# A fused graph-attention and mixture-of-experts kernel: expert tiles ordered in three parts, results added while tiles run, the first tile prepared in the last graph group, and the last tokens' steps moved to VectorE

## The chip, the cores and the metric

One core of a Trainium2 chip runs the whole program. The metric is device time of one launch in microseconds (us). A core has five engines with instruction streams of their own: PE (TensorE, matmuls and transposes), DVE (VectorE), ACT (ScalarE), POOL (GpSimd) and SP (SyncE, which here only issues DMAs). They meet at semaphores only. An engine runs its stream in order, so a wait holds everything queued behind it on that engine.

## The reference

```python
x = x + relu(softmax(mask(leaky(left_i + right_j), adj)) @ layernorm(x))   # 4096 nodes, 128 wide
xt = layernorm(x)                                     # then a router picks 2 of 8 experts per token
probs = softmax(xt @ Wr + br); top_p, top_idx = top_k(probs, 2); weights = top_p / top_p.sum()
xe = layernorm(xt)[None] * ln_g[:, None] + ln_b[:, None]
h = gelu(einsum('end,edh->enh', xe, W1) + b1)         # 8 experts, 128 -> 512
y = einsum('enh,ehd->end', h, W2) + b2                # 512 -> 128
x = x + sum over the two chosen experts of weights * y
```

The kernel computes only the two chosen experts of each token: it writes every token's normalised row twice into a DRAM buffer sorted by expert (`routed_rows`), runs tiles of 256 rows, and writes each tile's rows back to the slot of their token (`results`, two copies of 4096 rows).

## The kernel before

**Graph phase.** Eight groups (`group(g)`) of 512 target nodes. In each, PE runs 32 blocks: `add_up(g, b)` adds 128 source nodes (L1160), `turn` transposes the adjacency mask (L1144), DVE makes the weights of a block (L986) up to 4 blocks ahead. While group g runs, the other engines do the "post" work of group g-1 in fixed slots between blocks: sums saved (`save_sums`), relu, added to x, two layer norms (`post_moments`, POOL's `pow`), router logits, softmax, top 2, ranks, and slots in `routed_rows` (`post_slots`, `post_slots_out`). POOL then scatters the rows by indirect DMA (`scatter(g, i)`, L436, two per call, 8 per group). The post work of group 7 has no later group, so it runs between the first expert tiles.

**Tile phase.** `NT` = 39 tiles, enough for any split over the experts. A table in SBUF gives each tile's expert and its first row. It is made in two parts: the first `EARLY` = 16 tiles are full tiles out of the tokens of groups 0 to 5, their table is ready in group 7 (`early_table`, DVE). The rest is known only when group 7's tokens have slots (`count_last` to `fill_last`, DVE, before its steps 7 to 11). `table_ok` counts the two parts.

Each engine runs `steps(engine, body, before)`: for k = 0 to 38 first the calls in `before[k]`, then `body(k)`. In step k:

- SP (`rows_in`) loads the 256 rows of tile k (L345), up to four tiles ahead of `info`. Before steps 12, 13 and 14 it writes padding rows behind the experts' last tokens (`pads`, L329), and before step 16 `all_rows_out` waits for the pads, for `table_ok` 2 and for all 64 scatters (`scattered`).
- PE transposes the rows of tile k+2 (`rows_T`, L1236), runs `up` of tile k+1 (12 matmuls, L1248) and `down` of tile k (16 records, L1259).
- ACT runs `gelu` of tile k (L682), `turn_out` of tile k+2 (L674) and `gate` of tile k-1 (L689).
- DVE runs `info` of tile k (L1035, L1036), `out_y` of tile k-1 (L1044), and `fetch_w1` and `low_part` of tile k+2 (L1022, L1023, L1028). `rows_T` of tile k+3 waits for that `low_part`.
- POOL (`send`) writes the 256 gated rows of tile k to `results` by two indirect DMAs (L519), after `carry_wait` (L425).

POOL's order at the seam is `scatter(6, 0)`, `scatter(6, 1)`, `last_power(0)` (which waits for DVE's `post_moments(7, 0)`, L482), `scatter(6, 2)`, `scatter(6, 3)`, then `send(0)` and so on, with `second_power` before `send(2)`, half of group 7's scatters (`last_rows`) before `send(5)` and the other half (`last_rows_too`) before `send(6)`.

PSUM: `up` of tile k uses banks 0 and 1 for even k, 2 and 3 for odd k. Banks 0 and 1 also hold the sums of the graph phase, so PE waits for `save_sums(7)` before the first tile.

**End.** When all sends have landed SP loads `results` in four pieces of 8 token columns, each two DMAs of 512 KB (L353). DVE adds the two copies (L1079) and x (L1080), SP stores (L357).

Of the kernel before, what the change touches and what calls it, by code (L numbers as in the profile page):

```python
# [29 lines left out]
P = 128  # L30
N = 4096
# [29 lines left out]
EARLY = 16  # L61

# [38 lines left out]
def build(nc, x, adj, context, W_common, w_left, b_left, w_right, b_right,  # L101
          Wr, br, ln_g, ln_b, W1, b1, W2, b2, out):
    ctx = ExitStack()
    with ctx:
# [26 lines left out]
        ident = sb("ident", [P, P])  # L131
        ones = sb("ones", [P, P])
# [43 lines left out]
        ntile = sb("tiles_per_expert", [P, 4, E])  # L176
        ntile_i = sb("tiles_per_expert_int", [P, 2, E], I32)
        kk = sb("tile_numbers", [P, NT])
        cmp = sb("tile_past_expert", [P, 2, E, NT])
# [7 lines left out]
        taken = sb("tiles_taken_early", [P, 3, E + 1])  # L187
# [11 lines left out]
        res = ring[:].rearrange("p a b c -> p (a b c)").rearrange("p (k t d) -> p k t d", k=2, t=T)  # L199
# [30 lines left out]
        w1_there, last_var, last_bias = sem("w1_there"), sem("last_var"), sem("last_bias")  # L230
# [6 lines left out]
        res_ld, summed, stored = [sem(f"results_loaded{k}") for k in range(4)], sem("summed"), sem("stored")  # L237
# [17 lines left out]
        def steps(engine, body, before):  # L255

            for k in range(EARLY):
                for serve in before.get(k, ()):  # L260
                    serve()
                body(k // UNROLL, k % UNROLL)
            for serve in before.get(EARLY, ()):
                serve()
            with engine.Fori(EARLY // UNROLL, LAST) as h:
                for q in range(UNROLL):
                    body(h, q)
            for q in range(NT - UNROLL * LAST):
                body(LAST, q)
# [12 lines left out]
        def _(sp):  # L282
# [58 lines left out]
            def rows_in(h, q):  # L341
                if not (isinstance(h, int) and UNROLL * h + q < XS):
# [4 lines left out]
            steps(sp, rows_in, {12: (lambda: pads(0, 3),), 13: (lambda: pads(3, 6),), 14: (lambda: pads(6, E),),  # L347
                                EARLY: (all_rows_out,)})
            for q in range(UNROLL):
                sp.wait_ge(sent[q], 32 * ((NT - q + UNROLL - 1) // UNROLL))  # L350
            for k in range(4):
                for o in range(2):
                    sp.dma_start(res[:, o, 8 * k:8 * k + 8],  # L353
                                 results[o * N:(o + 1) * N].rearrange("(p t) d -> p t d", p=P)[:, 8 * k:8 * k + 8]).then_inc(res_ld[k], 16)
            for k in range(4):
                sp.wait_ge(summed, k + 1)
                sp.dma_start(out_v[:, 8 * k // IT:(8 * k + 8) // IT], by_group(res[:, 0, 8 * k:8 * k + 8])).then_inc(stored, 16)  # L357
            sp.wait_ge(stored, 16 * 4)

        @block.gpsimd  # L360
        def _(pool):
# [14 lines left out]
            for t, pattern, base, mult in ((iota8[:], [[1, E]], 0, 0), (region0[:], [[REGION, E]], 0, 0), (carry[:], [[REGION, E]], 0, 0),  # L376
# [5 lines left out]
                           allow_small_or_imprecise_dtypes=True).then_inc(consts, 1)  # L382

# [116 lines left out]
            ROWS_AT = 5  # L500
# [20 lines left out]

            steps(pool, send, {2: (second_power,), ROWS_AT: (last_rows,), ROWS_AT + 1: (last_rows_too,)})

        @block.scalar
        def _(act):
# [51 lines left out]
            def post_norm(g, last=False):  # L577
                if last:
                    act.wait_ge(last_bias, 1)
                else:  # L580
                    act.wait_ge(norm_ok, 4 * g + 2)
# [9 lines left out]
            def post_tokens(g, last=False):  # L591
                if last:
                    act.wait_ge(last_bias, 2)
                else:
                    act.wait_ge(norm_ok, 4 * g + 4)
# [31 lines left out]

            def ln_columns():
# [38 lines left out]
            save_sums(G - 1)  # L667
# [8 lines left out]
            def gelu(h, q):  # L676
# [4 lines left out]
                for j in range(HB):  # L681
                    last = nc.scalar.activation(hT[:, q % 2, j], ps[:, psH + 2 * (q % 2) + j // 2, (j % 2) * TR:(j % 2 + 1) * TR],  # L682
# [12 lines left out]
            post_relu(G - 1)  # L695
            turn_out(0, 1)

            def step(h, q):
# [15 lines left out]
        def _(dve):  # L714
# [157 lines left out]
            def post_x(g):  # L872

                dve.wait_ge(relu_ok, g + 1)
                rows = slice(IT * g, IT * (g + 1))
                nc.vector.tensor_tensor(xt[:, rows], xt[:, rows], y1[:], ALU.add).then_inc(x_new, 1)

# [14 lines left out]
            def post_bias(g, k):  # L892
                m = [pm[:, k, n] for n in range(8)]
                dve.wait_ge(norm_ok, 4 * g + (2 * k + 2))
                nc.vector.tensor_tensor(m[7], m[5], m[6], ALU.mult).then_inc(last_bias, 1)

            def count_tiles(over):

                own(nc.vector.tensor_tensor(ntile[:, 0], carry[:], region0[:], ALU.subtract))
                own(nc.vector.tensor_scalar(ntile_i[:, 0], ntile[:, 0], float(over), None, ALU.add))  # L900
                own(nc.vector.tensor_scalar(ntile_i[:, 1], ntile_i[:, 0], TR.bit_length() - 1, None, ALU.logical_shift_right))
                own(nc.vector.tensor_copy(ntile[:, 1], ntile_i[:, 1]))

            def first_sums_of_tiles():

                own.mark(nc.vector.tensor_scalar(ntile[:, 2], ntile[:, 1], -float(TR), float(REGION), ALU.mult, ALU.add))
                own(nc.vector.tensor_copy(ntile[:, 3, 0:1], ntile[:, 1, 0:1]))
                sum_tiles(1, E // 2)

            def sum_tiles(e0, e1):  # L910
# [393 lines left out]
```

## Time and profile before

| | us |
|---|---|
| median of 3 runs | 483.33 (482.34 to 484.71) |
| the profiled execution: its time | 482.65 |
| its span, first to last instruction | 480.5 |
| graph phase ends on PE | 308.6 |
| first `down` starts | 316.3 |
| last `down` ends | 455.7 |
| last send landed, first load of results | 461.6 |

Engine busy shares of the span: PE 90%, DVE 70%, ACT 63%, POOL 50%. All times below are counted from the start of the span. A row of the timeline gives start, duration, engine, line, operation, tensors and count. In square brackets stands the idle time of the engine just before and what ended it. Merged rows give the sum of what they hold.

### The profile page before, as it was taken

How to read it: one execution, taken by the hardware profiler on the slowest of the kernel's cores; microseconds unless marked ns; L12 is line 12 of the kernel's file. 1: busy time of each engine (PE TensorE's matmuls, PEld its weight loads, DVE VectorE, ACT ScalarE, POOL GpSimd, SP SyncE). 2: the span in 40 equal slices, each digit the busy share in tenths (PEclk: the TensorE clock that was granted, in tenths of full speed). 3: DMA queues.
4: the chain of work that ended last, by engine and by line, in shares of the span. 5: the costliest groups of instructions: out<-in, count | busy, mean ns of one | idle time of the engine just before them, and what ended most of it. 6: DMA issues, size and time to landing. Idle time of an engine off the chain costs nothing.

```text
span 480.5 us, 11698 instructions
## 1 busy us (share of the span) xinstructions
PE 430.6 (90%) x3764; PEld 425.1 (88%) x3765; DVE 335.9 (70%) x1050; ACT 304.6 (63%) x597; POOL 238.6 (50%) x433
## 2 busy tenths in 40 slices
PE   2689999999999999999999999789799999999900
PEld 2589999999999999999999999789789999999800
DVE  1999888898877787788778788665675545454316
ACT  1269885666757757747847845276867777777600
POOL 3137114155255255356256257366678776766620
PEclk9779999999999999999999999999999999999965
DMA  7999999997995898895895812022253323222159
GB/s 246 399 386 324 326 358 299 334 368 276 321 299 184 284 351 288 281 300 172 260 325 174 261 68 56 18 68 54 62 162 107 93 74 85 73 81 74 40 183 363
DMA packets 60566, 101.84 MB, mean 212 GB/s; under 512 B 5216, under 2 KB 19200, under 8 KB 60512
## 3 DMA queue, kind: packets, MB, share of 16 engines
q1 hardware_dynamic: 54944, 91.08, 58.2%
q0 software_dynamic: 4848, 9.94, 6.3%
q8 instruction: 29, 0.48, 0.4%
q10 hardware_dynamic: 720, 0.13, 0.2%
q14 instruction: 25, 0.20, 0.1%
HBM read 87.67 MB, written 13.47 MB: 210 GB/s over the span
## 4 chain that ended last, share of the span: by engine, by line
PE 76%; DVE 6%; DMA 5%; SPq 4%; issue 3%; ACT 3%; POOL 1%; DVEq 1%; ACTq 0%; POOLq 0%
PE psum L1160 45%; PE psum L1259 11%; PE psum L1248 8%; PE psum L1144 6%; DMA wide<-in_L_gnn_context 2%; DMA adj_ring<-results 2%; PE psum L1175 1%; PE psum L1195 1%; PE psum L1236 1%; DVE products L763 1%; ACT hidden_T L682 1%; DVE p_buf L986 1%; SPq L328 1%; SPq L329 1%; DMA tile_rows<-routed_rows 1%
## 5 line engine op out<-in xcount | busy, mean ns | idle before, releaser
L1160 PE MATMUL psum<-x_norm_aug,p_buf 128*128 128x129 f32 x2048 | 247.2, 277 | 0.6 <-DVE p_buf L986 0.6
L1160 PEld LDWEIGHTS psum<-x_norm_aug,p_buf 128*128 128x128 f32 x2048 | 237.5, 193 | 1.1 <-DVE p_buf L986 0.8
L986 DVE SCALAR_TENSOR_TENSOR p_buf<-beta_row,right_weight,psum 128x512 f32<-128x512 f32 x256 | 186.4, 743 | 31.7 <-PE psum L1160 25.4
L535 ACT ACTIVATE mask_ring<-adj_ring 128x1024 uint8<-128x1024 f32 x126 | 124.2, 1044 | 3.7 <-DMA adj_ring<-in_adj 3.7
L519 POOL DMA_INDIRECT results<-y_out,tile_dest x78 | 77.2, 989 | 21.1 <-issue 17.8
L1259 PE MATMUL psum<-wide,hidden_T 128*128 x624 | 76.5, 276 | 5.5 <-ACT hidden_T L682 5.3
L1259 PEld LDWEIGHTS psum<-wide,hidden_T 128*128 128x128 f32 x624 | 72.8, 192 | 6.6 <-issue 6.6
L436 POOL DMA_INDIRECT routed_rows<-payload,slot x64 | 63.4, 991 | 19.0 <-issue 18.5
L682 ACT ACTIVATE hidden_T<-psum,ln_and_b_columns 128x256 f32<-128x256 f32 x156 | 61.3, 478 | 14.3 <-PE psum L1248 13.5
L1248 PE MATMUL psum<-tile_T_high,w_of_tile 128*128 128x256 f32 x312 | 64.8, 290 | 0.0
L425 POOL TENSOR_TENSOR held_pool<-held_pool 128x1 f32<-128x1 f32 x47 | 12.9, 275 | 78.6 <-DVE slot L864 61.4
L1248 PEld LDWEIGHTS psum<-tile_T_high,w_of_tile 128*128 128x128 f32 x312 | 50.5, 188 | 0.0
L1044 DVE TENSOR_TENSOR y_biased<-psum,b_row 128x256 f32<-128x256 f32 x39 | 16.6, 425 | 45.5 <-PE psum L1259 41.1
L583 ACT ACTIVATE y<-x_rows,post_mean_scratch 128x128 f32<-128x128 f32 x32 | 13.2, 482 | 51.1 <-POOL post_mean_scratch L405 50.2
L1248 PE MATMUL psum<-tile_T_low,w_of_tile 128*128 128x256 f32 x156 | 43.6, 279 | 0.0
L1144 PE MATMUL psum<-ident,mask_ring 128*128 128x128 f32 x256 | 39.7, 279 | 2.1 <-ACT mask_ring L535 1.9
L1144 PEld LDWEIGHTS psum<-ident,mask_ring 128*128 128x128 f32 x256 | 30.3, 144 | 3.1 <-ACT mask_ring L535 2.5
L689 ACT ACTIVATE y_out<-y_biased,tile_gate 128x128 f32<-128x128 f32 x78 | 27.2, 397 | 9.0 <-DVE y_biased L1044 8.8
L1248 PEld LDWEIGHTS psum<-tile_T_low,w_of_tile 128*128 128x128 f32 x156 | 29.4, 188 | 0.0
L1022 DVE CAST w_of_tile<-w_high 128x512 fp32r x39 | 17.0, 436 | 16.1 <-issue 14.4
L390 POOL TENSOR_TENSOR post_mean_scratch<-post_stats 128x4 f32<-128x4 f32 x14 | 2.8, 200 | 44.2 <-DVE hold L819 31.9
L674 ACT ACTIVATE tile_T_high<-psum 128x256 fp32r<-128x256 f32 x39 | 15.1, 387 | 11.0 <-PE psum L1236 11.0
(188 smaller groups left out, 420.4 us busy)
## 6 DMA issues: line engine op xcount, KB each, us to landing
adj_ring<-in_adj SPq DMA_DIRECT2D x64, 1024.0 KB, 7.8
tile_rows<-routed_rows SPq DMA_DIRECT2D x39, 130.0 KB, 2.2
wide<-in_L_gnn_context SPq DMA_DIRECT2D x8, 512.0 KB, 9.2
adj_ring<-results SPq DMA_DIRECT2D x8, 512.0 KB, 7.1
x_rows<-in_x SPq DMA_DIRECT2D x4, 512.0 KB, 12.5
wide<-in_L_ffn_W SPq DMA_DIRECT2D x1, 2048.0 KB, 16.0
out<-adj_ring SPq DMA_DIRECT2D x4, 512.0 KB, 4.6
results<-y_out,tile_dest POOLq DMA_INDIRECT x78
```

The lines of the kernel that those rows point to most:

```text
L436: pool.indirect_dma_start(out=routed_rows, out_offset=bass.IndirectOffsetOnAxis(ap=slot[:, i, k:k + 1], axis=0), in_=pay[:, i, k], in_offs ...
L519: pool.indirect_dma_start(out=results, out_offset=bass.IndirectOffsetOnAxis(ap=dq[:, q, a:a + 1], axis=0), in_=yo[:, q, a], in_offset=None ...
L535: last = nc.scalar.activation(mring[:, n % RING, at], ring[:, n % RING, at], ACT.Sign)
L682: last = nc.scalar.activation(hT[:, q % 2, j], ps[:, psH + 2 * (q % 2) + j // 2, (j % 2) * TR:(j % 2 + 1) * TR], ACT.Gelu, bias=b1c[:, bas ...
L689: last = nc.scalar.activation(yo[:, q, a], yb[:, q % 2, a], ACT.Copy, scale=gq[:, q, a:a + 1])
L986: nc.vector.scalar_tensor_tensor(pbuf[:, b % DEEP], beta_row[:, g % 2], wv[:, b:b + 1], turned_mask(b), ALU.max, ALU.mult).then_inc(masked, 1)
L1022: nc.vector.tensor_copy(w1e[:, q % 2, 0], w1_hi[:, bass.ds(e * H, H)])
L1044: nc.vector.tensor_tensor(yb[:, q % 2], ps[:, psY[q % 2], 0:2 * D].rearrange("p (a d) -> p a d", a=2), b2_row[:, bass.ds(e * D, D)].unsque ...
L1144: last = nc.tensor.transpose(ps[:, TURN + n % RING, i * P:(i + 1) * P], mring[:, n % RING, i].bitcast(FP32), ident[:])
L1160: last = nc.tensor.matmul(at, pbuf[:, b % DEEP, i * P:(i + 1) * P], xh[:, b], start=(b == 0 and i % 2 == 0), stop=(b == NB - 1), skip_grou ...
L1248: last = nc.tensor.matmul(at, w1e[:, q % 2, part, j * P:(j + 1) * P], rows[:, q % 2], start=(n == 0), stop=(n == 2))
L1259: last = nc.tensor.matmul(ps[:, psY[q % 2], a * D:(a + 1) * D], hT[:, q % 2, j, a * P:(a + 1) * P], w2[:, bass.ds(e * H + j * D, D)], star ...
```

## The change

- **Three parts.** The table's late part orders 16 sections instead of 8: what the first 16 tiles left of the tiles that groups 0 to 5 have opened, then the tiles that only groups 6 and 7 open. The tiles of groups 0 to 5 number at most 31, so `OPENED` = 32: after tile 31 the results of token columns 0 to 23 are complete.
- **Results added while tiles run.** `results` is handled in five pieces (`PIECES`: three of 8 columns, two of 4). SP loads the first three after its last `rows_in`, once tiles 0 to 31 are sent. DVE adds piece 0 before its steps 37 and 38. SP stores it and only then waits for all sends and loads the last two pieces.
- **First tile in the last group.** `rows_T(0, 0)` on PE and `fetch_w1(0, 0)` on DVE move behind block 29 of group 7. `up` swaps its bank pairs, so tile 0 doesn't wait for `save_sums(7)`. A one-column Gelu (`gelu_table`) in group 7 takes the table load.
- **Last tokens.** Relu, the norm and both token copies of group 7 move from ACT to DVE. The post steps are spread over DVE steps 1 to 10 and the table over 10 to 13. On POOL `second_power` moves from before step 2 to before step 1, and `ROWS_AT` goes from 5 to 10. SP's pads move by one step.
- **Table in group 7.** One instruction per block instead of chains (running sums by a triangle mask).

```diff
+OPENED = 32
+LATE = 2 * E
+        PIECES = ((0, 0, QT), (1, 0, QT), (2, 0, QT), (3, 0, QT // 2), (3, QT // 2, QT))   # QT = T // 4
 # SP
-            steps(sp, rows_in, {12: (lambda: pads(0, 3),), 13: (lambda: pads(3, 6),), 14: (lambda: pads(6, E),),
+            steps(sp, rows_in, {13: (lambda: pads(0, 3),), 14: (lambda: pads(3, 6),), 15: (lambda: pads(6, E),),
                                 EARLY: (all_rows_out,)})
+            for q in range(UNROLL):
+                sp.wait_ge(sent[q], 32 * (OPENED // UNROLL))
+            for n in range(3):
+                piece_in(n)
+            piece_out(0)
             for q in range(UNROLL):
                 sp.wait_ge(sent[q], 32 * ((NT - q + UNROLL - 1) // UNROLL))
...
+            for n in range(3, len(PIECES)):
+                piece_in(n)
+            for n in range(1, len(PIECES)):
+                piece_out(n)
 # POOL
-            ROWS_AT = 5
+            ROWS_AT = 10
-            steps(pool, send, {2: (second_power,), ROWS_AT: (last_rows,), ROWS_AT + 1: (last_rows_too,)})
+            steps(pool, send, {1: (second_power,), ROWS_AT: (last_rows,), ROWS_AT + 1: (last_rows_too,)})
 # ACT
+                    if g == G - 1 and c == 6:
+                        gelu_table()
-            save_sums(G - 1)
...
             turn_out(0, 0)
-            post_relu(G - 1)
+            save_sums(G - 1)
             turn_out(0, 1)
-            between = {2: (lambda: post_norm(G - 1, last=True),),
-                       3: (lambda: post_T(G - 1),),
-                      5: (lambda: post_exp(G - 1),),
-                      6: (lambda: post_tokens(G - 1, last=True),),
+            between = {5: (lambda: post_T(G - 1),),
+                      7: (lambda: post_exp(G - 1),),
 # DVE: 4 tensor_scalar of 128x128 each in last_relu, last_norm and last_tokens, one 128x512 copy in last_tokens_too
+                    if g == G - 1 and b == 29:
+                        first_w1()
             low_part(0, 0)
-            post_x(G - 1)
             fetch_w1(0, 1)
+            post_sums(G - 1)
             low_part(0, 1)
-            post_moments(G - 1, 0)
+            last_relu()
-            between = {2: (lambda: post_bias(G - 1, 0),), 3: (lambda: post_moments(G - 1, 1),),
-                      4: serve(22, 23), 5: (lambda: post_bias(G - 1, 1), *serve(25, 26, 27)), 6: serve(30, 31),
-                      7: (count_last,), 8: (first_sums_of_tiles,), 9: (sum_last,),
-                       10: (lambda: compare_tiles(NT - EARLY),), 11: (fill_last,)}
+            between = {1: (last_x,), 2: (lambda: post_moments(G - 1, 0),), 3: (lambda: post_bias(G - 1, 0), last_norm),
+                       4: (lambda: post_moments(G - 1, 1),), 6: (*serve(22, 23), lambda: post_bias(G - 1, 1)), 7: (last_tokens,),
+                       8: (*serve(25, 26, 27), last_tokens_too), 10: (*serve(30, 31), count_last),
+                       11: (late_counts,), 12: (compare_last,), 13: (sum_last, fill_last),
+                      NT - 2: (lambda: add_pair(0),), NT - 1: (lambda: add_rows(0),)}
             steps(dve, step, between)
             out_y(LAST, NT - UNROLL * LAST - 1)
+            for n in range(1, len(PIECES)):
+                add_pair(n)
+                add_rows(n)
 # PE
+                    if g == G - 1 and b == 29:
+                        rows_T(0, 0)
-                    at = ps[:, psH + 2 * (q % 2) + j // 2, (j % 2) * TR:(j % 2 + 1) * TR]
+                    at = ps[:, psH + 2 * ((q + 1) % 2) + j // 2, (j % 2) * TR:(j % 2 + 1) * TR]
-            pe.wait_ge(sums_free, 2 * G)
-            rows_T(0, 0)
             rows_T(0, 1)
             up(0, 0)
-            between = {3: (lambda: post_T(G - 1),), 4: (lambda: post_logits(G - 1),), 6: (lambda: post_ranks(G - 1),),
+            between = {4: (lambda: post_T(G - 1),), 5: (lambda: post_logits(G - 1),), 9: (lambda: post_ranks(G - 1),),
```

## Rows read from the trace of the kernel before

**Rows 1.** Busy time by stage: us, then PE, PEld, DVE, ACT, POOL, clock, DMA.

```profile
276.60:308.60 32.00, 31.36 (x281) 30.89 (x280) 26.29 (x87) 12.06 (x24) 15.84 (x34) 1.00 0.15 44
...
316.30:371.50 55.20, 49.83 (x423) 48.18 (x424) 33.40 (x148) 41.27 (x109) 39.63 (x52) 1.00 0.36 97
371.50:457.00 85.50, 84.08 (x736) 83.70 (x734) 40.14 (x143) 63.66 (x172) 59.75 (x79) 1.00 0.27 74
```

**Rows 2.** Chain that ended last, two `down` one tile apart: start, us.

```profile
445.13 1.78 PE psum L1259 x16
...
448.55 1.78 PE psum L1259 x16
```

**Rows 3.** Timeline, seam between graph and tiles: PE and one ACT row.

```profile
309.24 0.41 PE L1236 MATMUL psum<-ident,tile_rows 128*128 128x128 f32 x2 [0.68 <-ACT graph_sums L568]
...
311.38 0.41 PE L1236 MATMUL psum<-ident,tile_rows 128*128 128x128 f32 x2 [1.73 <-DVE tile_T_low L1028]
...
313.32 1.28 ACT L682 ACT_TABLE_LOAD   x1 [1.11 <-PE psum L1248]
...
316.34 2.05 PE L1259 MATMUL psum<-wide,hidden_T 128*128 x16 [1.19 <-ACT hidden_T L682]
```

**Rows 4.** Timeline of DVE: start of `info` in two steps, one apart.

```profile
363.40 0.18 DVE L1035 CAST tile_dest<-tile_rows 128x2 uint32<-128x2 f32 x1
...
366.17 0.18 DVE L1035 CAST tile_dest<-tile_rows 128x2 uint32<-128x2 f32 x1
```

**Rows 5.** Groups by line and shape: a DVE tensor_scalar of 128x128.

```profile
L749 DVE TENSOR_SCALAR x_norm_aug<-x_rows,mean_scratch 128x128 f32<-128x128 f32 x8 | 2.7, 343 | 0.0
```

**Rows 6.** Timeline of DVE: start of `post_moments(7, 0)`.

```profile
313.11 0.29 DVE L815 BATCH_NORM_STATS2 post_stats<-x_rows 128x6 f32<-128x128 f32 x1
```

**Rows 7.** Timeline of POOL, from `last_power(0)` to a late `send`.

```profile
315.14 1.24 POOL L482 TENSOR_TENSOR post_mean_scratch<-post_mean_scratch,minus_half 128x4 f32<-128x4 f32 x1 [2.18 <-DVE post_mean_scratch L890]
...
321.23 0.21 POOL L425 TENSOR_TENSOR held_pool<-held_pool 128x1 f32<-128x1 f32 x1
...
342.25 0.21 POOL L445 COPY payload<-dest 128x8 f32<-128x8 f32 x1
...
347.99 0.24 POOL L425 TENSOR_TENSOR held_pool<-held_pool 128x1 f32<-128x1 f32 x1
...
350.96 0.98 POOL L436 DMA_INDIRECT routed_rows<-payload,slot  x1 [0.30 <-issue]
...
354.79 0.97 POOL L436 DMA_INDIRECT routed_rows<-payload,slot  x1 [0.30 <-issue]
...
369.42 0.24 POOL L425 TENSOR_TENSOR held_pool<-held_pool 128x1 f32<-128x1 f32 x1
...
372.10 0.21 POOL L425 TENSOR_TENSOR held_pool<-held_pool 128x1 f32<-128x1 f32 x1
```

**Rows 8.** Timeline of SP's DMA issues: pads and the loads behind them.

```profile
348.19 2.93 SPq L329 DMA_DIRECT2D routed_rows<-padding  x3
351.91 0.40 SPq L345 DMA_DIRECT2D tile_rows<-routed_rows  x1
...
357.37 0.40 SPq L345 DMA_DIRECT2D tile_rows<-routed_rows  x1
```

**Rows 9.** A row load in the chain, and PE's transposes of tile 16.

```profile
360.81 3.76 DMA tile_rows<-routed_rows
...
371.51 0.38 PE L1236 MATMUL psum<-ident,tile_rows 128*128 128x128 f32 x2
```

**Rows 10.** The end: last send's landing (chain), first and last add.

```profile
459.19 2.24 DMA results<-y_out,tile_dest
...
466.85 1.23 DVE L1079 TENSOR_TENSOR adj_ring<-adj_ring 128x1024 f32<-128x1024 f32 x1 [10.55 <-DMA adj_ring<-results]
...
476.09 1.23 DVE L1080 TENSOR_TENSOR adj_ring<-adj_ring,x_rows 128x1024 f32<-128x1024 f32 x1
```

**Rows 11.** Timeline of POOL: an indirect DMA beside DVE's casts.

```profile
362.76 1.23 POOL L519 DMA_INDIRECT results<-y_out,tile_dest  x1 [0.30 <-issue]
```

More of the change, by code:

```diff
@@ L268, in steps @@
             for q in range(NT - UNROLL * LAST):
+                for serve in before.get(UNROLL * LAST + q, ()):
+                    serve()
                 body(LAST, q)
@@ L900, in count_tiles @@
[L900 to L908, printed above, removed]
@@ new lines, in count_tiles, with shift_tiles, tiles_to, up_to @@
+                own.mark(nc.vector.tensor_scalar(tiles_i[:, 0], rows_of[:], float(over), None, ALU.add))
+            def shift_tiles():
+                own.wait()
+                own.mark(nc.vector.tensor_scalar(tiles_i[:, 1], tiles_i[:, 0], TR.bit_length() - 1, None, ALU.logical_shift_right))
+            def tiles_to(to):
+                own.wait()
+                own.mark(nc.vector.tensor_copy(to, tiles_i[:, 1]))
+            def up_to(each, n):
+                own.wait()
+                own.mark(nc.vector.tensor_tensor(sums_upto[:, 0:n, 0:n], each.unsqueeze(1).broadcast_to([P, n, n]), upto[:, 0:n, 0:n], ALU.mult))
@@ new lines, in sum_up_to, with skip_of_early, early_left @@
+            def sum_up_to(to, n):
+                own.wait()
+                own.mark(nc.vector.tensor_reduce(to, sums_upto[:, 0:n, 0:n], AX_X, ALU.add))
+            def skip_of_early():
+                own.wait()
+                own.mark(nc.vector.tensor_scalar(full[:, 2], full[:, 0], -float(TR), float(REGION), ALU.mult, ALU.add))
+            def early_left():
+                own.wait()
+                own.mark(nc.vector.tensor_tensor(taken[:, 0], full[:, 0], full[:, 1], ALU.subtract))
@@ new lines, in early_left_too, with take_early, cmp_of, compare_tiles @@
+            def early_left_too():
+                own.wait()
+                own.mark(nc.vector.tensor_scalar(taken[:, 1], taken[:, 0], float(EARLY), None, ALU.add))
+            def take_early():
+                own.wait()
+                own.mark(nc.vector.scalar_tensor_tensor(bounds[:, 0:E], taken[:, 1], 0.0, full[:, 0], ALU.max, ALU.min))
+            def cmp_of(k, m, n):
+                return cmp[:, k, 0:m * n].rearrange("p (e n) -> p e n", e=m)
+            def compare_tiles(ends, m, n):
+                own.wait()
+                own.mark(nc.vector.tensor_tensor(cmp_of(0, m, n), kk[:, 0:n].unsqueeze(1).broadcast_to([P, m, n]),
+                                                 ends.unsqueeze(2).broadcast_to([P, m, n]), ALU.is_ge))
@@ L1006, in sum_last, with compare_last @@
+            def compare_last():
+                compare_tiles(past[:], LATE, NT - EARLY)
+                compare_skips(counts[:, 1], LATE, NT - EARLY)
             def sum_last():
-                sum_tiles(E // 2, E)
-                own(nc.vector.scalar_tensor_tensor(ntile[:, 2], taken[:, 1, 0:E], float(TR), ntile[:, 2], ALU.mult, ALU.add))
+                sum_compared(LATE, NT - EARLY)
+                own.wait()
+                own.mark(nc.vector.scalar_tensor_tensor(tab[:, 3, 0:NT - EARLY], cmp_of(0, LATE, NT - EARLY)[:, E - 1], -float(E),
+                                                        tab[:, 0, 0:NT - EARLY], ALU.mult, ALU.add))
@@ L1010, in fill_last @@
             def fill_last():
-                fill_table(EARLY, NT - EARLY)
-                nc.vector.scalar_tensor_tensor(table[:, 1, EARLY:NT], taken[:, 0, 0:1].broadcast_to([P, NT - EARLY]), float(TR),
-                                               tab[:, 2, 0:NT - EARLY], ALU.mult, ALU.add).then_inc(table_ok, 1)
+                fill_table(EARLY, NT - EARLY, 3)
+                own.wait()
+                nc.vector.tensor_scalar(table[:, 1, EARLY:NT], tab[:, 2, 0:NT - EARLY], starts[:, 0:1], None, ALU.add).then_inc(table_ok, 1)
```

219 lines of the change are left out of this document (135 added, 84 removed).

## The prediction, made before the changed kernel was run

> **What bounds the kernel now.** I read the busy time by stage first. From 371.5 to 457.0 PE works 84.08 of 85.5 us: the late tiles are bound by PE. From 316.3 to 371.5 it works 49.83 of 55.2, so 5.4 us lie idle among the first 14 tiles [rows 1]. The chain of waits gives the pace: two `down` one tile apart start 3.42 us apart, and each lasts 1.78 [rows 2]. The timeline of the seam shows 7.8 us between PE's last graph matmul (308.56, which is 309.24 less the 0.68 of waiting) and the first `down` at 316.34 [rows 3]. Last comes the end: the last send's landing at 461.43, loads issued at once, the first add at 466.85, the last over at 477.31 [rows 10], the span's end at 480.5. In those 19 us PE does nothing.
>
> So there is idle time in three places: at the seam, in tiles 0 to 13, at the end. The question for the first two is what holds tile 16, because its rows can't be loaded before all 64 scatters have landed. In the kernel before, PE reaches the transposes of tile 16 at 371.51 [rows 9] without a wait. Whatever the change gains ahead of that is kept only if the scatters move forward with it.
>
> **The seam.** Tile 0's transposes and its weights go into block 29 of group 7, so after the last graph matmul comes 0.28 of delay for those transposes and then tile 1's transposes: at about 308.85 in place of 311.38 [rows 3], 2.5 us earlier. DVE's fetch costs nothing on the path, since DVE waits for PE's ranks in front of block 30; without that cover it would be at most DVE's step of 2.77 [rows 4]. The wait for the saved sums (0.68) and tile 0's turn through ACT and DVE (the rest of the 2.14 between the two transposes) lie in that 2.5. The table load of 1.28 goes to ACT's idle time in group 7. First `down`: 316.34 - 2.5 - 1.28 = 312.55, that is 3.8 us earlier. The early table's spreading I cost at nothing: PE worked 31.36 of the last group's 32.0 us [rows 1], so 0.6 is the bound of its gain.
>
> **The first 16 tiles.** DVE's own step takes 2.77 us (info to info) [rows 4] against PE's 3.42, so 0.65 per step is free for other work. New on DVE are 12 tensor_scalar of 128x128; the nearest row has 0.34 for one [rows 5], so 4.1 in all, plus one 128x512 copy (0.34 to 1.4, one such row to four) and wider table steps (368 elements for 184). The table's cost I bound between the old one and twice it, about 5 to 8 us over three steps; I take 6. Most of this is paid by free time, and the old waits of DVE on PE's logits and ranks go. What exceeds the free time stops PE; I reckon 3 to 5 us in steps 3 to 13, about what is lost now. All of this decides only if tile 16 doesn't.
>
> **Tile 16: POOL's chain.** `post_moments(7, 0)` moves from before DVE's step 0 to before step 2. Behind its result POOL's queue holds `last_power(0)`, four scatters of group 6, `send(0)`, `second_power`, `send(1)` to `send(9)`, four scatters of group 7, `send(10)` and the last four. Five more sends than before now stand ahead of group 7's scatters. Step by step:
>
> - The first `down` ends at 312.55 + 1.78 = 314.3. DVE's `out_y(0)`, `fetch_w1(3)` and `low_part(3)` take 2.0 of its 2.77: 316.4. The moments take 2.03 until POOL starts on them (313.11 [rows 6] to 315.14): 318.4, 3.3 us later than before although the tiles start earlier.
> - `last_power(0)` 1.24; four scatters from 316.38 to 321.23, 4.85; one send 2.68 (369.42 to 372.10); `second_power` 1.24: 10.0, so 328.4. Its input is ready by then, after DVE's step 4.
> - Nine sends at 2.68: 24.1, so 352.5. Four scatters of group 7 with their preparation, 342.25 to 347.99: 5.74. The send between, 347.99 to 350.96: 2.97. From there to the start of the last scatter, 350.96 to 354.79: 3.83 [rows 7]. That gives 365.1.
> - Landing 2.24 [rows 10]: 367.3. Then SP's load of tile 16, 3.76 by the row of such a load in the chain [rows 9]: 371.1.
>
> So PE gets tile 16 at 371.1 where it had it at 371.51. The lower bound is 370, with a load at the page's median of 2.2. The upper bound is 374: `send(9)` waits for `gate(9)`, and DVE's step 10 (slots and counts, about 2 us) can hold that up to 2.5 us beyond POOL's own time. I take a little under half of this, 372.1: 0.6 us later than before.
>
> A second gate stands close behind. The pads now wait for DVE's step 10, at about 350, and SP needs 3.72 us from the first pads to the next load (348.19 to 351.91) and 5.46 from that load to the next one (351.91 to 357.37) [rows 8]. Loads 13, 14 and 15 then go out near 354, 359.5 and 363, PE waits at tile 13 and 14, and tile 16 couldn't come before 369 even if POOL were faster. So the gain of 3.8 at the seam is eaten: in place of busy waiting in tiles 0 to 13, PE stands at tiles 13 to 16.
>
> From tile 16 on nothing of the pace changes, 3.42 per tile; the order of the parts changes which rows are read, not how many.
>
> **The end.** Three loads (3 MB) go out after the last row load, some 18 us before the last send lands. They run beside the last tiles, and the first piece's adds sit in DVE's steps 37 and 38, which have no fetch; their 2.5 us are hidden. If piece 0 were late, `out_y(36)` would be behind it, at a cost of its lateness less the 1.5 us of slack that `down` of the last tile has. Pieces 1 and 2 need 4 x 1.25 = 5 us of DVE after the last `out_y` at 456.3, done at 461.3, when the last send lands at 461.43. What is left: 1 MB of loads from 461.6. Before, the first 1 MB had landed at 466.85 with more queued behind; I take the same for the last piece. Its two adds are half as long, 0.64 each: 468.15. From the last add's end to the span's end it was 480.5 - 477.31 = 3.2: 471.4. That is 9.1 us less. Bounds: 9.7 less if the halves land sooner and the last store, half as large, is faster; 6.0 less if the 1 MB of stores of pieces 1 and 2 stands before the last load (at most 3.1 us: the 6 MB of the old end in its 18.9).
>
> **Sum.** 0.6 - 9.1 = -8.5. The profiled execution took 482.65, so 474.15; the median of the runs lies 0.68 above that execution, so 474.8. With the bounds of tile 16 (-1.5 to +2.5) and of the end (-9.7 to -6.0) the forecast runs from 472.1 to 479.8.
>
> **Rivals.**
> 1. The seam's gain is kept: POOL's sends run ahead and the pads' loads overlap. For it: the old kernel's scatters were done some 10 us before tile 16. Against it: the sum above has no idle time in it from 318.4 on, it is made of instructions alone. Price: -3.8 - 9.1, so 470.4.
> 2. The end gives less: the three loads beside the last tiles slow the sends, or the first adds come late, and about half of the 9.1 is lost: 479.4. For it: sends and loads share the DMA engines. Against: the DMA share of the last tiles is 0.27 [rows 1], and the last send is issued after the three loads have landed.
> 3. Slower than before: DVE holds POOL. One indirect DMA that started beside DVE's casts took 1.23 in place of 0.97 [rows 11], 0.26 more. POOL's chain to tile 16 has 34 of them. If each were held by as much, 8.8 us go onto tile 16 and the whole gain is gone, 483.6; from 0.32 each it is slower by over 0.5%. Against: the casts are there already, and its neighbours took 0.97 and 0.98 [rows 7]. What DVE adds is 13 instructions of this kind, at most 13 x 0.26 = 3.4: 478.2.
> 4. The change doesn't do what it says: `table_ok` 2, now made at DVE's step 13, comes last at tile 16. It is reckoned at 364 to 367, so it hides behind the scatters; if the wide table steps cost twice what I take, it is 373 and the time 477.
>
> The Trainium skill (SBUF — State Buffer, section "SBUF: two separate sides") says that VectorE and GpSimd share a port pair as an exclusive lock, that copies and tensor_scalars in a two-port mode hold it for the whole instruction, and that GpSimd then can't write the descriptors of its DMAs; it tells of a DMA of 620 ns that took 3100 ns so. By that rule each of the 13 added instructions could cost 2.5 us, 32 us in all, and the change would lose. The row beside it shows 0.26, a tenth, so I leave rival 3 at a small chance.
>
> **How the numbers follow.** Forecast 0.62; rival 1 0.10; rival 2 0.10; rival 3 0.10, of which 0.04 end above 485.7 and 0.02 within 0.5%; rival 4 0.08. The measurement can tell about 0.5%, 2.4 us. All but rival 3's upper part and a part of rival 2 lie below 480.9: faster 0.89, same 0.06, slower 0.05. The range leaves out rival 1's far end and rival 3's upper part: 471.0 to 480.0.
>
> **What would show it.** First `down` near 312.6 and no table load between tiles. POOL without idle time from 318 to 365. PE waiting for row loads at tiles 13 to 16, 5 to 9 us in all, and tile 16's transposes between 370 and 374. The last send's landing within 2 us of 462. After it four loads, and an end 9 to 10 us later. I am wrong if PE passes tile 16 before 369, if POOL idles in its chain, or if the stretch behind the last send is longer than 12 us.

## The result, and the profile after

The changed kernel takes 476.47 us (median of 4 runs, 475.25 to 477.2) beside 483.02 of the kernel before in the same set, so the medians lie 6.6 us apart. The ratio measured for the set is 0.9844 (95% interval 0.9826 to 0.9863), which would be 7.5 us. The forecast was 474.8, its range 471.0 to 480.0. The profiled execution took 475.25, its span 473.5; it is the fastest of the four.

Busy time by stage (stretch; sum, then PE, PEld, DVE, ACT, POOL, granted clock, DMA share, GB/s), cut near the same events as [rows 1]: last graph group, tiles up to the transposes of tile 16, late tiles. The second row begins 2 us after the first `down`; PE doesn't idle in those 2 us.

```profile
276.00:307.80 31.80, 31.80 (x291) 31.79 (x291) 27.95 (x88) 14.43 (x27) 16.54 (x35) 1.00 0.18 55
313.60:370.36 56.76, 48.18 (x409) 47.23 (x406) 38.37 (x164) 36.51 (x95) 42.34 (x55) 0.97 0.33 91
370.36:454.00 83.64, 83.49 (x719) 83.31 (x720) 40.36 (x141) 62.02 (x167) 55.05 (x73) 0.98 0.38 115
```

The middle stage has 8.6 us in which PE does nothing, 3.2 more than before. The gain at the seam sits there.

The seam on the timeline: tile 1's transposes, the first `down`, and the table load, now in group 7. They answer to [rows 3].

```profile
298.73 1.28 ACT L664 ACT_TABLE_LOAD   x1
...
307.89 0.38 PE L1326 MATMUL psum<-ident,tile_rows 128*128 128x128 f32 x2
...
311.57 2.05 PE L1385 MATMUL psum<-wide,hidden_T 128*128 x16 [0.23 <-ACT hidden_T L721]
```

PE goes from the last graph matmul into tile 1 with no wait, and the first `down` starts 4.77 us earlier than before. About 0.7 of that was there before the seam (308.56 then, 307.89 now): PE was busy in all of the last group's 31.8 us.

POOL's chain on the timeline, from the moments to the last scatter of group 7; it answers to [rows 7].

```profile
317.58 1.04 POOL L522 TENSOR_TENSOR post_mean_scratch<-post_mean_scratch,minus_half 128x4 f32<-128x4 f32 x1 [5.40 <-DVE post_mean_scratch L957]
...
326.92 1.04 POOL L522 TENSOR_TENSOR post_mean_scratch<-post_mean_scratch,minus_half 128x4 f32<-128x4 f32 x1 [0.62 <-issue]
...
352.90 1.07 POOL L476 DMA_INDIRECT routed_rows<-payload,slot  x1 [0.15 <-POOL held_pool L465]
...
364.55 0.97 POOL L476 DMA_INDIRECT routed_rows<-payload,slot  x1 [0.31 <-issue]
```

Then PE's waits for row loads on the timeline: tiles 13, 14 and 16.

```profile
353.26 0.69 PE L1326 MATMUL psum<-ident,tile_rows 128*128 128x128 f32 x2 [2.86 <-DMA tile_rows<-routed_rows]
...
358.46 0.44 PE L1326 MATMUL psum<-ident,tile_rows 128*128 128x128 f32 x2 [0.27 <-DMA tile_rows<-routed_rows]
...
370.36 0.69 PE L1326 MATMUL psum<-ident,tile_rows 128*128 128x128 f32 x2 [4.63 <-DMA tile_rows<-routed_rows]
```

The chain of waits around the third: the last scatter lands, tile 16's rows are loaded, PE takes them, `up`, `down`.

```profile
364.55 2.33 DMA routed_rows<-payload,slot
...
368.04 2.28 DMA tile_rows<-routed_rows
...
371.05 2.45 PE psum L1340 x12
373.50 1.78 PE psum L1385 x16
...
375.50 1.42 PE psum L1340 x12
```

Here `up` takes 2.45 us, and one tile later 1.42. The windows (the clock is the number ahead of the DMA share) say why:

```profile
371.00:372.00 1.00, 1.00 (x7) 1.00 (x6) 0.43 (x3) 0.85 (x3) 0.02 (x1) 0.50 0.43 118
...
373.00:374.00 1.00, 1.00 (x9) 1.00 (x9) 0.00 (x0) 0.29 (x1) 0.70 (x2) 0.89 0.03 2
```

PE stood still for 4.63 us, and the granted clock after it is 0.50, 1.2 GHz in place of 2.4. The first `up` behind the wait pays 1.03 us, and the transposes ahead of it 0.31 (0.69 in place of 0.38). From the transposes of tile 16 to the next `down` it takes 3.14 us. In the kernel before, this stretch took 1.80, from 371.51 [rows 9] to this `down` in its chain:

```profile
373.31 1.78 PE psum L1259 x16
```

So the low clock costs 1.34 us here.

The end: timeline of SP, POOL and DVE, and the last send in the chain, beside [rows 10].

```profile
440.45 1.77 SPq L373 DMA_DIRECT2D x_norm_aug<-results  x4
...
455.44 0.98 POOL L559 DMA_INDIRECT results<-y_out,tile_dest  x1 [0.15 <-POOL held_pool L465]
456.73 1.72 POOL L559 DMA_INDIRECT results<-y_out,tile_dest  x1 [0.30 <-issue]
458.47 0.45 POOL L465 TENSOR_TENSOR held_pool<-held_pool 128x1 f32<-128x1 f32 x1
459.07 1.79 POOL L559 DMA_INDIRECT results<-y_out,tile_dest  x1 [0.15 <-issue]
...
456.40 1.22 DVE L1191 TENSOR_TENSOR x_norm_aug<-x_norm_aug 128x1024 f32<-128x1024 f32 x1
457.65 1.22 DVE L1196 TENSOR_TENSOR x_norm_aug<-x_norm_aug,x_rows 128x1024 f32<-128x1024 f32 x1
458.79 1.22 DVE L1191 TENSOR_TENSOR mask_ring<-mask_ring 128x1024 f32<-128x1024 f32 x1
460.04 1.23 DVE L1196 TENSOR_TENSOR mask_ring<-mask_ring,x_rows 128x1024 f32<-128x1024 f32 x1
...
461.17 2.24 DMA results<-y_out,tile_dest
...
469.84 0.69 DVE L1196 TENSOR_TENSOR adj_ring<-adj_ring,x_rows 128x512 f32<-128x512 f32 x1
```

Three pieces are loaded some 20 us before the last send lands, and from that landing (463.41) to the span's end are 10.1 us where there were 19.1. But two of the last three indirect DMAs (a send is two of them) take 1.72 and 1.79 in place of 0.97 and 0.98, while DVE runs the adds of pieces 1 and 2, and the last send lands 2.0 us later than before.

### The profile page after: what moved, and what is told of

Read it like the earlier page. It is cut to its first block, busy times and chain, and to the rows that moved or that the text cites. A ratio compares the mean times of both kernels' runs of the same rounds, so it can differ in the third digit from the quotient of the medians.

```text
span 473.5 us, 11698 instructions
## 1 busy us (share of the span) xinstructions
PE 434.9 (92%) x3764; PEld 430.9 (91%) x3765; DVE 340.5 (72%) x1056; ACT 300.1 (63%) x585; POOL 240.0 (51%) x435
## 4 chain that ended last, share of the span: by engine, by line
PE 75%; POOL 8%; DMA 7%; issue 3%; DVE 3%; ACT 2%; SPq 1%; POOLq 0%; ACTq 0%; DVEq 0%
PE psum L1282 46%; PE psum L1385 9%; PE psum L1340 8%; PE psum L1266 6%; POOL results L559 5%; DMA wide<-in_L_gnn_context 2%; POOL routed_rows L476 2%; DMA adj_ring<-in_adj 2%; PE psum L1317 1%; DMA routed_rows<-payload,slot 1%; PE psum L1326 1%; ACT mask_ring L575 1%; PE psum L1297 1%; DVE products L800 1%; DMA adj_ring<-results 1%
## 5 line engine op out<-in xcount | busy, mean ns | idle before, releaser
L559 POOL DMA_INDIRECT results<-y_out,tile_dest x78 | 78.3, 1004 | 21.0 <-issue 16.0
L1340 PE MATMUL psum<-tile_T_high,w_of_tile 128*128 128x256 f32 x312 | 67.0, 297 | 0.0
L1340 PEld LDWEIGHTS psum<-tile_T_high,w_of_tile 128*128 128x128 f32 x312 | 52.5, 196 | 0.0
L1340 PE MATMUL psum<-tile_T_low,w_of_tile 128*128 128x256 f32 x156 | 44.7, 287 | 0.0
L620 ACT ACTIVATE y<-x_rows,post_mean_scratch 128x128 f32<-128x128 f32 x28 | 11.5, 482 | 48.4 <-POOL post_mean_scratch L445 48.4
L1340 PEld LDWEIGHTS psum<-tile_T_low,w_of_tile 128*128 128x128 f32 x156 | 30.6, 196 | 0.0
```

The costliest lines, as they stand in the source:

```text
L559: pool.indirect_dma_start(out=results, out_offset=bass.IndirectOffsetOnAxis(ap=dq[:, q, a:a + 1], axis=0), in_=yo[:, q, a], in_offset=None ...
L1340: last = nc.tensor.matmul(at, w1e[:, q % 2, part, j * P:(j + 1) * P], rows[:, q % 2], start=(n == 0), stop=(n == 2))
```

## The experiments

e1 to e4 ran beside a kernel before of 483.30 us, e5 to e7 beside 484.12, e8 and e9 beside 484.09. Across sets the ratios are compared; the changed kernel's is 0.9844. A difference is given "by medians" and, times the kernel before, "by ratios" where the two are apart. My theory was that the seam's gain is lost at tile 16 behind POOL's chain and the pads, that the end gives the whole gain, and that the late adds hold POOL's last sends. The rivals were: part of the seam's gain is kept, DVE's moved steps cost something, the sends are slowed by the loads. The order of the tiles in three parts and the table in group 7 were not tried apart.

**e1: the end as before.**

```diff
-            for q in range(UNROLL):
-                sp.wait_ge(sent[q], 32 * (OPENED // UNROLL))
-            for n in range(3):
-                piece_in(n)
-            piece_out(0)
...
-            for n in range(3, len(PIECES)):
+            for n in range(len(PIECES)):
                 piece_in(n)
...
-            for n in range(1, len(PIECES)):
+            for n in range(len(PIECES)):
                 piece_out(n)
...
-                       11: (late_counts,), 12: (compare_last,), 13: (sum_last, fill_last),
-                      NT - 2: (lambda: add_pair(0),), NT - 1: (lambda: add_rows(0),)}
+                       11: (late_counts,), 12: (compare_last,), 13: (sum_last, fill_last)}
...
-            for n in range(1, len(PIECES)):
+            for n in range(len(PIECES)):
                 add_pair(n)
                 add_rows(n)
```

> The changed kernel with its end undone: all five pieces of the results are loaded after the last send has landed, and all adds come after that. Theory (the whole gain is made behind the last send, the seam and the first 16 tiles net to nothing): the last send lands 2 us earlier than in the changed kernel, since no add runs beside it, and the stretch behind it is again 19 us. Time 483.7, the kernel before within 1 us. Rival (the seam or the spread steps also gave something): 480 or less.

Measured: 483.58, ratio 1.0007 (0.9994 to 1.0019). With the end taken back nothing is left: the seam, DVE's moved steps and the three parts together make no difference that this measurement shows. The last sends on POOL's timeline are undisturbed:

```profile
457.00 0.97 POOL L554 DMA_INDIRECT results<-y_out,tile_dest  x1 [0.30 <-issue]
...
459.65 0.97 POOL L554 DMA_INDIRECT results<-y_out,tile_dest  x1 [0.30 <-issue]
```

**e3: late adds only behind the last send.** POOL sets a flag behind its last send, and DVE waits for it ahead of the adds of pieces 1 to 4.

```diff
 # POOL, behind its steps
+            nc.gpsimd.memset(held[:, 6:7], 0.0).then_inc(all_issued, 1)
 # DVE
             out_y(LAST, NT - UNROLL * LAST - 1)
+            dve.wait_ge(all_issued, 1)
```

> The changed kernel with VectorE's adds of pieces 1 to 4 waiting until GpSimd has issued its last send. Theory (the adds, two operands in SBUF, hold GpSimd's indirect DMAs): the last two slow ones go from 1.72 and 1.79 us back to about 0.97, the last send lands near 461.6 in place of 463.4, the adds of pieces 1 and 2 still end before the last pieces are there. Time 474.2. Rival (the loads of the first pieces or piece 0's store slow these sends): they stay at 1.7, and the time is 476.5 to 478.

Measured: 474.28, ratio 0.9812 (0.9786 to 0.9837), under the changed kernel by 2.2 us by medians and 1.5 by ratios; the two intervals overlap a little. What decides is the trace. The last sends and the first of the delayed adds:

```profile
457.09 0.96 POOL L559 DMA_INDIRECT results<-y_out,tile_dest  x1 [0.30 <-issue]
...
458.44 0.98 POOL L559 DMA_INDIRECT results<-y_out,tile_dest  x1 [0.16 <-issue]
459.73 0.97 POOL L559 DMA_INDIRECT results<-y_out,tile_dest  x1 [0.30 <-issue]
...
460.85 1.22 DVE L1192 TENSOR_TENSOR x_norm_aug<-x_norm_aug 128x1024 f32<-128x1024 f32 x1 [4.00 <-POOL held_pool L563]
```

All indirect DMAs take 0.96 to 0.98 again, though the three loads are where they were. So the adds held POOL, not the loads. From ACT's last `gate` to the start of the last send's second DMA it is 2.85 us, where the changed kernel has 4.66 and the kernel before 2.86. Putting the adds 4 us later costs little: they still end before the last piece is there. But from the landing (461.98) to the span's end it is 10.6 us here in place of 10.1; why was not tried.

**e6: the seam as before** (the first tile's transposes, weights, table load and the order of the saved sums; the banks stay swapped).

```diff
-                    if g == G - 1 and b == 29:
-                        rows_T(0, 0)
...
+            pe.wait_ge(sums_free, 2 * G)
+            rows_T(0, 0)
             rows_T(0, 1)
```

> The changed kernel with the seam alone undone: first tile's transposes and weights behind the last group, saved sums ahead of them, Gelu's table load between the tiles. Theory (GpSimd's chain to tile 16 starts from VectorE's moments, two steps after the first tile, so the seam's time goes through it): the first down 3 to 4 us later, tile 16 as much later, time 479.8. Rival (tile 16 is held by something that doesn't start from the first tile): 476.5.

Measured: 479.7, ratio 0.9921 (0.9903 to 0.9939). First `down` and POOL's start:

```profile
315.33 2.05 PE L1380 MATMUL psum<-wide,hidden_T 128*128 x16 [0.82 <-ACT hidden_T L719]
...
321.35 1.04 POOL L522 TENSOR_TENSOR post_mean_scratch<-post_mean_scratch,minus_half 128x4 f32<-128x4 f32 x1 [10.31 <-DVE post_mean_scratch L955]
...
374.35 0.44 PE L1323 MATMUL psum<-ident,tile_rows 128*128 128x128 f32 x2 [4.66 <-DMA tile_rows<-routed_rows]
```

Everything up to tile 16 is 3.8 to 4.0 us later, and the wait at tile 16 is as long as before. The seam's gain does reach the end, but only to pay for the chain that the change has made longer. That is why e1 shows zero and e6 a loss of 0.8%.

**e2: all of group 7's scatters before step 8**, ahead of `send(8)` and `send(9)`, not half of them before step 10 and half before step 11.

```diff
-            ROWS_AT = 10
-            steps(pool, send, {1: (second_power,), ROWS_AT: (last_rows,), ROWS_AT + 1: (last_rows_too,)})
+            ROWS_AT = 8
+            steps(pool, send, {1: (second_power,), ROWS_AT: (last_rows, last_rows_too)})
```

> The changed kernel with group 7's eight scatters in one block ahead of send 8 on GpSimd, in place of four ahead of send 10 and four ahead of send 11. Theory (GpSimd's chain of sends ahead of the scatters holds tile 16): slots are known at 346.3 in the changed kernel's trace, send 7 ends at 346.9, the last scatter starts near 356.5 and lands by 359; the second table part at 363 becomes the last to come, tile 16's transposes move from 370.4 to about 366.3, and the low clock after the 4.6 us wait (1.0 us) goes. Time 471.5. Rival (pads and table are as late as the scatters): 475.5 or more.

Measured: 472.23, ratio 0.9765 (0.9736 to 0.9794), under the changed kernel by 4.2 us by medians and 3.8 by ratios. On the timeline the last scatter starts 8.5 us earlier, and the wait at tile 16 shrinks from 4.63 to 1.05:

```profile
356.08 0.96 POOL L476 DMA_INDIRECT routed_rows<-payload,slot  x1 [0.30 <-issue]
...
354.64 0.69 PE L1326 MATMUL psum<-ident,tile_rows 128*128 128x128 f32 x2 [4.65 <-DMA tile_rows<-routed_rows]
...
368.06 0.44 PE L1326 MATMUL psum<-ident,tile_rows 128*128 128x128 f32 x2 [1.05 <-DMA tile_rows<-routed_rows]
```

I had expected tile 16 at 366.3. It came later because the wait at tile 13 grew from 2.86 to 4.65 and put DVE's table behind it, at 364.80 in place of 362.96; why that wait grew was not tried. In the chain the table is now what tile 16 waits for, rival 4 of the prediction at last:

```profile
364.55 0.25 DVE tile_table_int L1120
...
365.84 2.17 DMA tile_rows<-routed_rows
```

**e4: the pads one step later** (before the row loads 14, 15 and 16).

```diff
-            steps(sp, rows_in, {13: (lambda: pads(0, 3),), 14: (lambda: pads(3, 6),), 15: (lambda: pads(6, E),),
-                                EARLY: (all_rows_out,)})
+            steps(sp, rows_in, {14: (lambda: pads(0, 3),), 15: (lambda: pads(3, 6),),
+                                EARLY: (lambda: pads(6, E), all_rows_out)})
```

> The changed kernel with SyncE's padding writes one step later, ahead of the row loads of tiles 14, 15 and 16 in place of 13, 14 and 15. Theory (GpSimd's chain decides at tile 16, the waits ahead of it are slack): TensorE's waits for rows at tiles 13 and 14 (2.9 and 0.3 us) vanish and the wait at tile 16 grows by about 4; time 476.5, within 0.8. Rival (these waits add up with the one at tile 16): 472.5.

Measured: 477.32, ratio 0.9881 (0.9854 to 0.9907), which overlaps the changed kernel's interval a little: nothing gained. The waits at tiles 13 and 14 are gone. PE stands at tile 15 for 0.77 us and at tile 16 for 8.67, more in all than the 7.76 of the changed kernel:

```profile
358.60 0.44 PE L1326 MATMUL psum<-ident,tile_rows 128*128 128x128 f32 x2 [0.77 <-DMA tile_rows<-routed_rows]
...
370.91 0.69 PE L1326 MATMUL psum<-ident,tile_rows 128*128 128x128 f32 x2 [8.67 <-DMA tile_rows<-routed_rows]
```

So there are two gates in a row, pads and scatters, as the prediction had it. Opening the pads' alone brings nothing.

**e7: the chain started earlier**: `post_moments(7, 0)` one DVE step earlier, `second_power` one send later.

```diff
-            between = {1: (last_x,), 2: (lambda: post_moments(G - 1, 0),), 3: (lambda: post_bias(G - 1, 0), last_norm),
+            between = {1: (last_x, lambda: post_moments(G - 1, 0)), 3: (lambda: post_bias(G - 1, 0), last_norm),
...
-            steps(pool, send, {1: (second_power,), ROWS_AT: (last_rows,), ROWS_AT + 1: (last_rows_too,)})
+            steps(pool, send, {2: (second_power,), ROWS_AT: (last_rows,), ROWS_AT + 1: (last_rows_too,)})
```

> The changed kernel with the moments of the last tokens one step earlier on VectorE (before its step 1) and the second power one step later on GpSimd (before send 2, so that it doesn't wait). Theory (chain of instructions without idle time from the moments to tile 16): the chain starts near 314.8 in place of 317.6, tile 16 comes 2.7 us earlier, near 367.7, the wait there falls from 4.6 to about 2 us; time 473.5, or 472.8 if the clock stays up. Rival (table at 363 and its load gate it): 475.5 or more.

Measured: 476.44, ratio 0.9847 (0.9823 to 0.987): nothing. I was wrong here. Counted from the first `down`, `last_power` starts at 3.26 us in place of 6.01, but the transposes of tile 16 come at 59.1 in place of 58.8. POOL's timeline shows where the 2.75 went (with a third such wait of 0.72):

```profile
343.82 0.33 POOL L465 TENSOR_TENSOR held_pool<-held_pool 128x1 f32<-128x1 f32 x1 [1.04 <-ACT y_out L728]
...
350.67 0.48 POOL L465 TENSOR_TENSOR held_pool<-held_pool 128x1 f32<-128x1 f32 x1 [1.23 <-ACT y_out L728]
```

The sends now wait for ACT's gates, 2.99 us in all. Ten sends stand ahead of the scatters, and `send(9)` can't go before tile 9 is done. POOL's own time and the pace of the tiles give nearly the same moment. An earlier start is worth nothing while the scatters stay behind `send(9)`; e2 is the edit that moves them.

**e5: e2, e3 and e4 together**, the three diffs above in one kernel.

> The changed kernel with the three edits together: scatters in one block ahead of send 8, pads one step later, adds behind the last send. Theory (three gates in a row stand ahead of tile 16, scatters at 365-367, table at 363-365, pads' row loads; each hides the ones behind it): scatters land near 358.5, the pads are out near 358.6, the table is ready near 360.2, so tile 16's transposes come near 363.3 where the pads alone left them at 370.9, with no low clock after it (1.0 us), and the last sends lose nothing. Time 466.5. Rival (the gains add up only as single ones: 4.2 of the scatters, 2.2 of the adds, nothing of the pads): 470.

Measured: 467.01, ratio 0.9673 (0.9637 to 0.9709). This beats both kernels: 17 us under before. One wait of PE for rows is left in the tile phase, at tile 14:

```profile
355.67 0.44 PE L1328 MATMUL psum<-ident,tile_rows 128*128 128x128 f32 x2 [1.95 <-DMA tile_rows<-routed_rows]
```

Alone e4 was worth nothing, e2 4.2 and e3 2.2 by medians (3.8 and 1.5 by ratios); together they give 9.5 (8.3 by ratios). The spans of the profiled executions say the same: 2.9 us less for e2, 0.9 for e3, 1.3 more for e4, 9.1 less for all three. So the rival, gains that only add up, falls. Tile 16's transposes come at 364.12 without a wait, where I had expected 363.3. The low clock that I had expected to go has moved to tile 14: from 356 to 358 the granted clock is 0.50 here too.

**e8: PE kept busy at tile 16.** The changed kernel, with five matmuls whose results aren't used ahead of PE's step 14.

```diff
+            def keep_busy(n):
+                for _ in range(n):
+                    nc.tensor.matmul(ps[:, Y_T], ident[:], w2[:, 0:4 * P], start=True, stop=True)
-            between = {4: (lambda: post_T(G - 1),), ...
+            between = {14: (lambda: keep_busy(5),), 4: (lambda: post_T(G - 1),), ...
```

> The changed kernel with five more matmuls of 512 columns on PE ahead of its step 14, where it stands waiting for the rows of tile 16. Their results are not used. In the changed kernel PE stood 4.63 us there, the granted clock behind it was 0.50 and up took 2.45 us where it takes 1.42 at full clock. Theory (the clock fell because PE stood still, and its price is on the path): the granted clock stays 1.00 behind tile 16, up takes 1.42, and the time is 1.0 us lower, 475.4 against 476.5. Rival (the 1.03 us is made up later, or the clock falls for another reason): 476.5, or a clock of 0.50 at the same place.

Measured: 475.05, ratio 0.9809 (0.9788 to 0.983). That is 1.4 us under the changed kernel's median, from another set, and the two intervals overlap a little. PE's timeline, the next `down` in the chain, and the window behind the wait:

```profile
367.04 4.46 PE L1403 MATMUL psum<-wide,ident 128*128 128x512 f32 x10
371.33 0.38 PE L1326 MATMUL psum<-ident,tile_rows 128*128 128x128 f32 x2
...
373.13 1.78 PE psum L1385 x16
...
371.33:373.00 1.67, 1.67 (x16) 1.67 (x15) 0.57 (x3) 0.96 (x3) 0.14 (x1) 1.00 0.46 121
```

The clock stays at 1.00 and `up` takes 1.42, as the theory has it. That the clock fell because PE stood still is shown. A gain in time is not. Tile 16's rows had landed at 369.84, and the five matmuls ran 1.5 us past that, which takes back the 1.34 of the low clock. The next `down` comes at 373.13 in place of 373.50, but e8's first `down` is as much earlier (311.22 in place of 311.57), and the profiled executions differ by 0.2 us (475.05 and 475.25). Where the 1.4 between the medians comes from stays open.

**e9: the same at tile 14 of e5**, with two matmuls.

```diff
-            between = {4: (lambda: post_T(G - 1),), ...
+            between = {12: (lambda: keep_busy(2),), 4: (lambda: post_T(G - 1),), ...
```

> The kernel with the three edits together (scatters before step 8, pads one step later, late adds behind the last send) and two more matmuls of 512 columns on PE ahead of its step 12, where it stood 1.95 us for the rows of tile 14 and the granted clock behind it was 0.50. Their results are not used. Theory: the clock stays at 1.00 from 352 to 360 and the time is 1.0 us lower, 466.0 against 467.0. Rival: no change, 467.0, since PE would wait as long for something else.

Measured: 466.7, ratio 0.9643 (0.9627 to 0.9659), no different from e5's. The clock is 1.00 from 346 to 376 and tile 15's transposes are 1.4 us earlier than in e5 (359.27 to 360.70), but the next wait takes it back. The chain says whose:

```profile
357.99 3.13 DMA routed_rows<-padding
...
362.11 2.34 DMA tile_rows<-routed_rows
364.50 0.44 PE psum L1328 x2
```

The last pads land at 361.1, and tile 16's load waits for them. The rival held, with the pads as the something else.

## Why the prediction was right, and where its terms were off

The mechanism and the sum held: the seam is eaten (e1, e6), and the gain is the end's (e1). That the sum came so near is in part luck: terms that were off both ways cancel, as the last paragraphs of this section add up. Term by term, the profiled execution beside the prediction's 474.15:

- **The seam.** First `down` at 311.57, forecast 312.55. All of the 1.0 lies ahead of tile 1's transposes (307.89, forecast 308.85); the 3.7 from there to `down` are as reckoned. Part of it may be the last group, which I costed at nothing, and part is spread: in e7, whose graph phase is the same, `down` started at 312.35. It wasn't tried apart. It moves everything behind it, tile 16 too.
- **DVE's added steps.** The nearest row gave 0.34 for a tensor_scalar; four in a row took 0.87 to 1.14, so 0.22 to 0.28 each. PE waited 0.8 us for ACT and not at all for DVE in these tiles, where I had reckoned 3 to 5 us of stops. They didn't hold POOL either: its scatters and sends in the chain took 0.95 to 1.09. The 2.5 us for each of the 13 added instructions, worked out beside the rivals, is a misreading: it takes over the example's figure whole. The section quoted there from the Trainium skill (SBUF — State Buffer, "SBUF: two separate sides") has GpSimd blocked until the VectorE instruction ends, and these last 0.22 to 0.28 us, the copy 0.43.
- **POOL's chain.** From `last_power` to the start of the last scatter it took 46.97 us; the sum of instructions had 46.7 (318.4 to 365.1). One wait of 0.62 lies in it, where the prediction had none.
- **Tile 16.** I took 372.1 out of 370 to 374. It was 370.36, at the lower end, because the chain began 0.8 earlier and `send(9)` didn't wait. From the last scatter's landing (366.88) to the transposes it took 3.48, and 3.76 was reckoned, but that is luck: the load itself took 2.28, and SP's 1.16 between landing and load are no term of the sum. The chosen 372.1 was meant to stand for the work behind it too, and there the low clock took back 1.34 us, which no step of the prediction names. From tile 16 on PE is 0.2 later than before (the next `down` at 373.50; 373.31 before), forecast 0.6. e7 shows that the upper bound's reason, the gates, is close by: a chain started 2.75 us earlier loses all of it to them.
- **The second gate.** Waits at tiles 13, 14 and 16 of 7.76 us in all; forecast 5 to 9. The two gates of the prediction are what e2, e4 and e5 show.
- **The last send: the missed term.** The prediction keeps its landing at 461.43; it was 463.41. The pace gives 0.2, and the sends held by the adds the rest: 0.75 + 0.25 + 0.81 = 1.8 us over the 0.97, 0.20 and 0.98 of undisturbed ones. e3 shows it by taking them away. Rival 3 had this mechanism but looked for it in POOL's chain to tile 16 and priced it by casts. And the step that lays 5 us of adds behind the last `out_y`, up to the last landing, took an interval on DVE for free without asking what POOL does in it. Rival 2's reason, loads that slow the sends, isn't seen: in e3 the loads stay and the indirect DMAs are quick.
- **The end.** From the landing to the span's end 10.1 us; forecast 10.0 (461.43 to 471.4).
- **The table.** `table_ok` 2 at 362.96, forecast 364 to 367; hidden, until e2 uncovered it. Rival 4's price of 477 for a table at 373 is too low by the prediction's own rows, since a load of 2.2 to 3.8 us comes behind the table: 375 to 377 for tile 16, 3 to 5 us over the 372.1. In e2 it was 3.3 us from table to transposes.

So the 8.5 us forecast as a gain were 7.4 in the profiled execution (482.65 less 475.25): 0.4 better at tile 16, 1.8 worse at the last sends, 0.1 worse in the end, 0.4 better in the time around the span (1.75 in place of 2.15). The rest of the distance from 474.8 to 476.47 is that the profiled execution is 1.2 under its median, where I had reckoned 0.7.

Rival 1 fell with e1. Rival 4 is seen only where the scatters no longer cover it.

## What to carry to other kernels

When work is moved ahead of a dependent load, sum the queue of the engine that feeds the load and look up the pace at which that queue is fed: the later of both decides, and starting the earlier one sooner is worth nothing (e7). Gates that stand one behind the other pay in full only when all are opened (e4 alone 0, e2 alone 4.2, with e3 9.5 us together by medians). Before putting adds on VectorE into "free" time, see whether GpSimd is issuing the last DMAs of the critical path just then (e3).

## What the runs showed of the hardware that was not expected

**An add on VectorE holds an indirect DMA that starts under it.** Beside adds of two SBUF tensors of 128x1024 (1.22 us each) it took 1.72 and 1.79 us, and 0.97 without. Both slow ones started 0.3 us into an add. One that starts just ahead of an add isn't held: at piece 0's first add it took 0.98, and as much at the same place in e2 to e9 (0.98 to 0.99). One that started in the last 0.1 us of an add (461.17) took 0.96.

```profile
449.03 0.98 POOL L559 DMA_INDIRECT results<-y_out,tile_dest  x1 [0.15 <-POOL held_pool L465]
...
449.08 1.22 DVE L1191 TENSOR_TENSOR x_norm_aug<-x_norm_aug 128x1024 f32<-128x1024 f32 x1
```

So whether an add costs anything hangs on which of the two starts first. The Trainium skill (SBUF — State Buffer, section "Who interferes with whom") lists the contention: a VectorE instruction with two SBUF inputs contends with a GpSimd instruction that reads SBUF, through a lock. The trace agrees that they contend, at about 0.8 us per DMA; no run shows how the lock works. The same section reports a probe in which `tensor_tensor` didn't stall a DMA, and infers that writing descriptors needs the write side, which `tensor_tensor` doesn't take; here adds did stall an indirect DMA, and the measurement decides. The 13 copies and tensor_scalars that the change adds showed no such cost (0.95 to 1.09 in the chain; one DMA that started under last_norm's tensor_scalars, at 320.17, took 0.96).

**The clock's price is paid behind a wait.** After waits of PE of 2.86 and 4.63 us the granted clock was 0.50, and with PE at work since 370.36 it was 0.89 in the window from 373 to 374. A wait of 1.95 in e5 had the same effect. With matmuls in the wait it stayed at 1.00 (e8, e9). On the path it costs 1.34 us at tile 16, 1.03 of them in one `up`; in the shadow of a later wait nothing (e9).
